# The two routed experts of the last layer on listed tokens, in nine units of 256

### Which function is being tuned?

```python
top1 = jnp.argmax(jax.nn.softmax(xf @ gate_w.T, axis=-1), axis=-1)
one_hot = jax.nn.one_hot(top1, 2, dtype=xf.dtype)
masked = xf[None, :, :] * one_hot.T[:, :, None]
h = jax.nn.relu(jnp.einsum('end,edh->enh', masked, w1) + b1[:, None, :])
expert_out = jnp.einsum('enh,ehd->end', h, w2) + b2[:, None, :]
routing_output = expert_out.sum(axis=0)
shared = jax.nn.relu(xf @ sw1 + sb1) @ sw2 + sb2
x = x + jnp.tanh(g_ffn[1]) * (routing_output + shared)
```

### Which lines change?

The shared expert still runs on all tokens, in four chunks of 8 blocks with no routed blocks among them. The normalized rows are also stored to memory as high and low parts (`h2_rows`), and the tokens with the shared expert's part (`x3_rows`). The gate difference is a one-column product per 128 tokens (`gates`). From its sign a list is made: tokens of expert 0, then those of expert 1, in nine units of 256 places, the unit on the border being listed for both experts, with rows that aren't the unit's own zeroed by a diagonal matrix in the turn. A unit's rows are gathered, turned on TensorE (`turn2`), taken through 8 blocks of 256 columns with weights at an offset read from a register, added to gathered rows of `x3_rows` and scattered to the output. What a token gets from the expert that it isn't routed to, relu(b1) @ w2, is subtracted in the hidden values (`floor2`) and added once for all tokens by `floor_rows`. The feed-forward part has no loops left.

```diff
+STEPS2 = TOK // SU + 1
+FIRST = NC * UB
+LAST = FIRST + STEPS2 * UB
...
+        ROWS_AT = {2: 1, 3: 2, 4: 3, 5: 4, 6: 6, 7: 7}
+        TURN_AT = {2: 2, 3: 3, 4: 4, 5: 5, 6: 7, 7: 8}
+        EVICT_AT = {3: 2, 4: 3, 5: 4, 6: 5, 8: 6, 9: 7}
+        LOW_GATES, HIGH_GATES, RANK, LIST = 6, 10, 12, 19
...
+            def fetch_rows(s):
...
+                for h in range(2):
+                    nc.gpsimd.indirect_dma_start(
+                        out=G2[s % 4][:, h, :], out_offset=None, in_=h2_rows,
+                        in_offset=bass.IndirectOffsetOnAxis(ap=list2[:, 2 * s + h:2 * s + h + 1], axis=0))\
+                        .then_inc(g_loaded[s % 4], 16)
...
+            for s in range(1, STEPS2):
+                if s + 4 < STEPS2:
+                    fetch_rows(s + 4)
+                store_x(s)
+                if s + 3 < STEPS2:
+                    fetch_x(s + 3)
...
+                    step.inc(nc.vector.tensor_scalar(H_hi[:, n % 4, 0:SU], act_s[:, n % 2, 0:SU],
+                                                     floor2[:, k, u:u + 1], None, ALU.subtract))
+                    step.wait()
+                    nc.vector.scalar_tensor_tensor(H_lo[:, n % 4, 0:SU], act_s[:, n % 2, 0:SU], floor2[:, k, u:u + 1],
+                                                   H_hi[:, n % 4, 0:SU], ALU.subtract, ALU.subtract)\
+                        .then_inc(h_split, 1)
...
+            def floor_rows():
...
+                for n in range(2 * UB):
+                    w = slice((UB + n) * 2 * D + D, (UB + n + 1) * 2 * D)
+                    f_hi, f_lo = (f[:, n:n + 1].broadcast_to([P, P]) for f in (floor_hi, floor_lo))
+                    last = three(ps[:, 4, 0:D], f_hi, f_lo, wr_hi[:, w], wr_lo[:, w], n == 0, n == 2 * UB - 1)
...
+            def gates(n):
+
+                for t in (2 * n, 2 * n + 1):
+                    c = slice(t * P, t * P + P)
+                    for k in range(KC):
+                        last = three(ps[:, 2, t:t + 1], hT_hi[:, k, c], hT_lo[:, k, c], gd_hi[:, k:k + 1],
+                                     gd_lo[:, k:k + 1], k == 0, k == KC - 1)
...
-            def difference(c):
-
-                cc = ds(c * CH, CH)
-                for k in range(KC):
-                    last = three(ps[:, 2, :], gd_hi[:, k, :], gd_lo[:, k, :], hT_hi[:, k, cc], hT_lo[:, k, cc],
-                                 k == 0, k == KC - 1)
-                last.then_inc(diff_done, 1)
...
+                    for k in range(KC):
+                        last = three(ps[:, n % 2, 0:SU], block_at(n, at, wr_hi, k, P), block_at(n, at, wr_lo, k, P),
+                                     gT2[:, q % 2, k, :], gT2[:, q % 2, KC + k, :], k == 0, k == KC - 1)
...
+                    k = (n - FIRST) // UB
+                    if u == 0:
+                        pe.wait_ge(y_added, NC + max(k - 1, 0))
+                    tiles, bank = 2, 4 + k % 2
+                    w_hi, w_lo = (block_at(n, at, t, 2, D) for t in (wr_hi, wr_lo))
...
+            at = None
+            for n in range(LAST):
+                if n + 2 == FIRST:
+                    at = expert2()
+                if n + 2 < LAST:
+                    hidden(n + 2, at)
...
+                if n == LOW_GATES:
+                    pe.wait_ge(gd_ready, 1)
+                    pe.wait_ge(x_added, B)
+                    pe.wait_ge(turns[2].lo_done, B - 2)
+                    for k in range(B - 2):
+                        gates(k)
...
+                if n >= FIRST - 4 and (n + 4) % UB == 0 and n + 4 < LAST:
+                    turn2((n + 4 - FIRST) // UB)
+                second(n, at)
```

More of the change, by code:

```diff
@@ new lines, in _, with fetch_x @@
+            x3_flat = x3_rows.rearrange("p t d -> (p t) d")
+            out_flat = out.rearrange("p t d -> (p t) d")
+            def fetch_x(s):
+                if s >= 4:
+                    pool.wait_ge(z_moved[s % 4], IN_BASE + 64 * (s // 4))
+                for h in range(2):
+                    nc.gpsimd.indirect_dma_start(
+                        out=X2[:, s % 4, h, :], out_offset=None, in_=x3_flat,
+                        in_offset=bass.IndirectOffsetOnAxis(ap=list2[:, 2 * s + h:2 * s + h + 1], axis=0))\
+                        .then_inc(z_moved[s % 4], 16)
@@ new lines, in store_x @@
+            def store_x(s):
+                pool.wait_ge(y_added, NC + s + 1)
+                for h in range(2):
+                    nc.gpsimd.indirect_dma_start(
+                        out=out_flat if s else x3_flat,
+                        out_offset=bass.IndirectOffsetOnAxis(ap=list2[:, 2 * s + h:2 * s + h + 1], axis=0),
+                        in_=X2[:, s % 4, h, :], in_offset=None).then_inc(z_moved[s % 4], 16)
+            pool.wait_ge(route_step, LIST_OUT)
+            pool.wait_ge(h_stored, ROWS_BASE + 16 * B)
@@ new lines, in _ @@
+            for s in range(4):
+                fetch_rows(s)
+            pool.wait_ge(x3_stored, 16 * NC)
+            fetch_x(0)
+            fetch_rows(4)
+            store_x(0)
+            pool.wait_ge(z_moved[0], IN_BASE + 64)
+            for s in range(1, 4):
+                fetch_x(s)
+            for s in range(1, STEPS2):
[4 more added lines that the diff above has]
+                    fetch_x(s + 3)
@@ L651, in _ @@
+            for n in range(4):
+                pool.wait_ge(z_moved[n], IN_BASE + 64 * ((STEPS2 - 1 - n) // 4 + 1))
         @block.scalar
@@ L837, in context_hi, with rows2_hi @@
                     .then_inc(c_hi_done, 1)
+            def rows2_hi(n):
+                act.wait_ge(turns[2].rows_ready, n + 1)
+                at = stage_at(n)
+                nc.scalar.activation(H2[:, n, :, 0:D], stage[:, 2 * at:2 * at + 2, :], ACT.Copy)\
+                    .then_inc(r2_hi_done, 1)
             def probabilities_hi(b, n):
@@ L1016, in _, with rows2 @@
                                            ALU.subtract).then_inc(gw_split, 1)
[L1018 to L1022, removed]
+            def rows2(n):
+                at = stage_at(n)
+                before_it = 0 if n == 3 else n if n < 3 else n - 1
+                since(dve, turns[2].turned, before_it)
+                since(dve, r2_lo_done, before_it)
                 for h in range(2):
[L1024 to L1027, removed]
+                    c = 2 * n + h
+                    last = nc.vector.tensor_scalar(stage[:, 2 * at + h, :], X[:, c, :], mean[:, c:c + 1],
+                                                   rstd[:, c:c + 1], ALU.subtract, ALU.mult)
+                last.then_inc(turns[2].rows_ready, 1)
             def turn_lo(t, n, bank):
@@ L1548, in add_switched @@
                                                           tgw[:, 3:4], xt, ALU.mult, ALU.add)
                 last.then_inc(y_added, 1)
[L1551 to L1559, removed]
-                        .then_inc(h_split, 1)
[L1561 to L1573, removed]
-                        turn_rows(turns[2], 2 * c + 2 + TURN_ROWS.index(u), 0)
-                    if u in TURN_LO and not last_chunk(c):
-                        turn_lo(turns[2], 2 * c + 2 + TURN_LO.index(u), 3)
@@ new lines, in diagonals, with turn2_lo @@
+            def diagonals(a, z):
+                for n in range(a, z):
+                    nc.vector.tensor_scalar(diag[:, n, :], identh[:, :], valid[:, n:n + 1], None, ALU.mult)\
+                        .then_inc(route_step, 1)
+            def turn2_lo(k):
+                dve.wait_ge(turns[2].turned, B + k + 1)
+                since(dve, h_done, FIRST + UB * (k - 1))
+                nc.vector.tensor_copy(gT2[:, k % 2, KC:2 * KC, :], ps[:, 2, :].rearrange("p (k n) -> p k n", k=KC))\
+                    .then_inc(turns[2].lo_done, 1)
@@ new lines, in add_routed @@
+            def add_routed(k):
+                dve.wait_ge(d_done, FIRST + UB * k + UB)
+                dve.wait_ge(z_moved[k % 4], IN_BASE + 64 * (k // 4) + 32)
+                xk = one(X2[:, k % 4, :, :])
+                nc.vector.scalar_tensor_tensor(xk, ps[:, 4 + k % 2, :], tgw[:, 3:4], xk, ALU.mult, ALU.add)\
+                    .then_inc(y_added, 1)
+            for n in range(LAST):
+                split(n)
+                if n == 1:
+                    context_lo(B - 1)
+                if n == 4:
+                    add_attention(B - 1)
+                    step.inc(batch_stats(B - 1))
+                    step.wait()
+                    moments(FFN_EARLY, NT)
+                if n == 6:
+                    dve.wait_ge(rstd_ready, 6 + B)
+                for k in range(2, B):
+                    if n == ROWS_AT[k]:
+                        rows2(k)
+                if n in EVICT_AT:
+                    turn_lo(turns[2], EVICT_AT[n], 3)
+                if n < FIRST + UB and n >= UB and n % UB == 0:
+                    add_shared2(n // UB - 1)
+                if n == HIGH_GATES + 1:
+                    second_mask()
+                if n == RANK + 1:
+                    slots2()
+                if n == RANK + 2:
```

(100 more changed lines are left out.)

398 lines of the change are left out of this document (271 added, 127 removed).

### What does the profiler show before the change?

How to read it: one execution, slowest core, us unless ns; L and a number is a source line. 1 busy time by engine, 2 the same in 40 slices (tenths; PEclk the granted TensorE clock), 3 DMA queues, 4 the chain that set the end, 5 groups by cost and what they waited for, 6 DMA issues and landing times.

```text
span 1152.7 us, 23768 instructions
## 1 busy us (share of the span) xinstructions
PE 947.7 (82%) x8314; PEld 689.2 (60%) x8315; DVE 679.5 (59%) x1392; ACT 478.6 (42%) x803; POOL 439.9 (38%) x410
## 2 busy tenths in 40 slices
PE   4365578888888885147998899989988999999998
PEld 3233366777777774115666566666766666666665
DVE  6985877333333334677576856759555655555544
ACT  4668624555455554225343342433543222222221
POOL 4868165555755543784453624521101100000000
PEclk9578579999999997658798987979989999999999
DMA  6355134655454584551211202110000000000000
GB/s 239 92 168 159 53 108 132 225 155 153 139 163 147 150 138 148 190 162 39 70 54 30 74 24 68 46 36 1 11 10 1 1 1 19 1 18 0 19 1 20
DMA packets 48649, 94.05 MB, mean 82 GB/s; under 512 B 7632, under 2 KB 30160, under 8 KB 48464
## 3 DMA queue, kind: packets, MB, share of 16 engines
q1 hardware_dynamic: 34768, 55.52, 14.8%
q0 software_dynamic: 13824, 37.77, 12.7%
HBM read 66.00 MB, written 25.17 MB: 79 GB/s over the span
## 4 chain that ended last, share of the span: by engine, by line
PE 61%; DVE 16%; POOL 9%; issue 8%; ACT 3%; DMA 2%; DVEq 0%; SPq 0%; ACTq 0%; POOLq 0%
PE ps L1590 17%; PE ps L1592 14%; PE ps L1591 14%; POOL HT L586 8%; PE ps L1717 3%; DVE X L1416 3%; PE ps L1881 2%; PE ps L1878 2%; PE ps L1828 1%; DVE nm L1357 1%; PE ps L1825 1%; PE ps L1848 1%; PE ps L1609 1%; PE ps L1858 1%; DVE big L1039 1%
## 5 line engine op out<-in xcount | busy, mean ns | idle before, releaser
L573 POOL DMA_INDIRECT HT<-h_rows,decs x160 | 155.2, 970 | 142.7 <-PE ps L1717 82.8
L586 POOL DMA_INDIRECT HT<-y_rows,slot_of x128 | 135.0, 1054 | 72.1 <-issue 36.0
L1590 PE MATMUL ps<-big,H_hi 128*128 128x256 f16 (+1 forms) x544 | 149.2, 274 | 6.3 <-DVE H_lo L1294 2.8
L1591 PE MATMUL ps<-big,H_hi 128*128 128x256 f16 (+1 forms) x544 | 149.1, 274 | 0.0
L1592 PE MATMUL ps<-big,H_lo 128*128 128x256 f16 (+1 forms) x544 | 148.4, 273 | 0.0
L897 ACT ACTIVATE act_s<-ps,cols 128x512 f32<-128x512 f32 x96 | 65.9, 687 | 176.0 <-PE ps L1592 175.9
L1590 PE MATMUL ps<-stage,big 128*128 128x128 f16 x640 | 134.8, 226 | 3.3 <-issue 2.7
L1592 PE MATMUL ps<-stage,big 128*128 128x128 f16 x640 | 135.4, 227 | 0.0
L1591 PE MATMUL ps<-stage,big 128*128 128x128 f16 x640 | 132.0, 222 | 0.0
L850 ACT ACTIVATE TM<-ps 128x768 f32<-128x768 f32 x64 | 51.9, 810 | 168.8 <-PE ps L1858 168.8
L1557 DVE CAST H_hi<-act_s 128x512 f16<-128x512 f32 x96 | 47.0, 489 | 105.9 <-ACT act_s L897 105.4
(11 more groups left out here) (306 smaller groups left out, 2544.8 us busy)
## 6 DMA issues: line engine op xcount, KB each, us to landing
y_rows<-HT SPq DMA_DIRECT2D x80, 256.0 KB, 2.2
ew_raw<-in_wexp SPq DMA_DIRECT2D x14, 384.0 KB, 3.6
qa<-in_wexp SPq DMA_DIRECT2D x13, 384.0 KB, 3.2
TM<-in_wrest SPq DMA_DIRECT2D x9, 480.0 KB, 3.7
pc_raw<-in_wexp SPq DMA_DIRECT2D x7, 384.0 KB, 3.8
HT<-h_rows,decs POOLq DMA_INDIRECT x160
ew_raw<-in_wrest SPq DMA_DIRECT2D x5, 480.0 KB, 4.0
TM<-in_ctx SPq DMA_DIRECT2D x4, 512.0 KB, 8.7
```

Of the source, the lines that this page charges most:

```text
L573: nc.gpsimd.indirect_dma_start(out=G[:, s % BODY, 2 * D * j:2 * D * j + 2 * D], out_offset=None, in_=h_rows, in_offset=bass.IndirectOffset ...
L586: nc.gpsimd.indirect_dma_start(out=Z[:, (g // 2) * TOP_K + k, :], out_offset=None, in_=y_rows, in_offset=bass.IndirectOffsetOnAxis(ap=slot ...
L1590: nc.tensor.matmul(o, a_hi, b_hi, start=start, stop=False, **kw)
L1591: nc.tensor.matmul(o, a_hi, b_lo, start=False, stop=False, **kw)
```

### How long did it take before?

| | us |
|---|---|
| median of 3 runs | 1152.07 |
| lowest and highest | 1151.72, 1153.0 |
| profiled execution, its own time | 1154.46 |
| span of the profile | 1152.7 |
| TensorE busy | 947.7 (82%) |
| VectorE busy | 679.5 (59%) |
| ScalarE busy | 478.6 (42%) |
| GpSimd busy | 439.9 (38%) |
| mean granted TensorE clock | 0.892 of full speed |

### Did it help?

Change in run time: -4.3%.

| | before | after |
|---|---|---|
| median, us | 1152.49 (1151.72 to 1153.0, 4 runs) | 1105.18 (1093.94 to 1107.65, 4 runs) |
| ratio, 95% interval | | 0.9571 (0.9505 to 0.9638) |
| span of the profile, us | 1152.7 | 1092.2 |
| TensorE busy, us | 947.7 | 880.9 |
| GpSimd busy, us | 439.9 | 504.3 |

The profile after is of its fastest run (1093.94 us). Against it the stages stand as follows, in us, read from the starts of single instructions in the traces: the first exponential of attention, the first relu of the feed-forward part, the last matmul, the end of the span.

The account below looks back on a forecast made before the run. The prediction took TensorE's matmuls to bound the last stage: 77 us off and about 28 on, so 1152 falls by 49 to about 1103 us, between 1089 and 1120, with a chance of 0.93 for faster.

Parts of the forecast that it names:

- the last stage is bound by TensorE's columns: Last stage before the change: TensorE busy 59.41 of 60 us at full clock, so its matmuls are what counts.
- routed blocks and gate difference go: Feed-forward part: 64 routed blocks become 72 of 256 columns, 72 us less; 24 wide gate-difference matmuls go, 5 us.
- the floor row's 48 matmuls: 48 narrow matmuls added on TensorE for the floor row, estimated to cost 5 us.
- 96 one-column gate matmuls: Gate matmuls added on TensorE, each with a weight load, estimated to cost 7 us together.
- the list: TensorE's added work for the list of tokens, estimated to cost 1.5 us.
- 72 small matmuls that turn gathered rows: Small matmuls added on TensorE to turn the gathered rows, estimated to cost 6 us.
- stalls and clock in the first blocks: Ten blocks holding all six remaining turns: VectorE about as loaded as TensorE, gates wait; 5 to 8 us, partly lower clock.
- a scatter instead of a store at the end: End of the kernel: a scatter instead of a plain store, costing perhaps 2 us.
- The rival: Nine units: late memory round trips cost each some 9 us at a falling clock, 1175 us; chance of slower 0.05.

### Why was the prediction right?

The forecast was 1103 us; the changed kernel took 1105.2 us in one set of runs and 1097.2 in another, against 1152.5 and 1151.7. The main cause is the one forecast: the last stage is bound by TensorE's columns, and 64 routed blocks of 512 columns became 72 of 256. From the first relu of the feed-forward part to the end the stage took 268.0 us before, twice alike, and 213.6 and 215.9 us after. By the distances between matmuls, 0.109 us for 256 columns and 0.216 for 512, the routed blocks and the gate difference give back 77.6 us; in the units TensorE was busy for 20.00 of 20 us at full clock.

The smaller terms of the sum were wrong in both directions. The stage changed by -54.4 us in the first profile of the changed kernel and by -52.1 in the second; of that:

| step | forecast, us | measured, us |
|---|---|---|
| routed blocks and gate difference go | -77 | -76.3, by count and distance of the matmuls (1.3 more lie ahead of the first relu) |
| the floor row's 48 matmuls | +5 | 0, in attention |
| 96 one-column gate matmuls | +7 | +2.5 (0.026 each) |
| the list | +1.5 | +0.5 |
| 72 small matmuls that turn gathered rows | +6 | +4.0 (0.056 each) |
| stalls and clock in the first blocks | +5 to +8 | +8.0 and +10.3, what is left of the sum in the two profiles |
| a scatter instead of a store at the end | +2 | +6.9 |

The floor row, the gates, the list and the turns were 12.5 us too dear together, the end 4.9 us and the stalls a few us too cheap. That these errors partly cancel is luck, and so is that one set's median lies 2 us from the forecast: single runs of the changed kernel lie up to 14 us apart.

- The floor row (the constant that all tokens get) was priced as if TensorE had no spare time where these matmuls run, in the first batch of attention. It has: with 45 of the 48 left out, TensorE's next turn started at the same time (560.62 us, and 560.64 with them), and the wait for VectorE ahead of it was 6.15 us instead of 1.25.
- A one-column matmul with its own weights was priced near 0.07 us and took 0.026: 72 of them ran from 914.13 to 916.0 us. The Trainium skill, page "TensorE: Matmul & The Clock Gate", section "Back-to-back issue gap", gives an issue floor of about 25 ns for 1 to 64 columns; the trace agrees.
- The stalls were forecast at the right place (six turns in the first ten blocks, with VectorE as loaded as TensorE) and somewhat too small. In the second profile TensorE waited 3.2 us ahead of a turn and 3.0 ahead of the gates, ran for 6.8 us at the half clock (1.2 of 2.4 GHz), and waited 0.9 and 1.6 us later. The first twelve blocks took 47.0 to 49.4 us in the six profiles that left them as they are. Moving the gates three blocks back made the whole stretch of matmuls 2.6 to 5.0 us shorter; leaving out GpSimd's three bias adds made the first twelve blocks 4.1 to 6.5 us shorter; moving the inverse roots, the gates and the bias adds made the whole stretch 4.8 to 7.1 us shorter.
- What the forecast left out of the stalls is that GpSimd's bias adds, three of which now fall among these blocks, hold up VectorE: a subtraction beside a 2.5 us add took 2.7 instead of 0.69 us, and without the adds no subtraction was slow. The kernel before had such meetings too (a cast of 0.49 us on the mean took 1.75 beside an add of 2.35), but TensorE waited near none of them. The Trainium skill, page "SBUF — State Buffer", section "SBUF: two separate sides", says that VectorE and GpSimd take a shared port pair for a whole instruction, whoever starts first, where VectorE reads two operands from SBUF and GpSimd reads SBUF as well. The trace agrees to about 0.15 us: the slow subtraction starts 0.35 us into the add and ends 0.54 us after it, and one by itself takes 0.69.
- The end was priced by the transfer alone. The last bytes land 4.7 us after the last matmul starts, nearly as soon as in the kernel before (4.3), but then GpSimd's closing drain runs alone for 6.4 us. With the last scatter left out the end was 2.2 us instead of 11.9; with four shared blocks put behind the routed units, so that the drain falls beside them and the plain store, it was 5.8, and the time 1092.0 us.
- The rival, round trips through memory that come late for every unit, didn't come about: TensorE's only wait at a unit's start was 1.3 us, once, for VectorE's last shared add. (Its 1175 us don't follow from its own numbers: nine times 9 us on top of 1103 make 1184.) How near it was another run shows: with one matmul in three left out of the routed blocks a unit fell from 10.9 to 8.7 us, not to the 7.4 of the columns, and it was VectorE (busy 9.1 of 10 us) that stood in the way, not GpSimd's transfers.

What stays open is the spread of the whole time, 1093 to 1108 us for the changed kernel. In the profiles it lies mostly in attention, which the change hardly touches (347.6 to 355.0 us, with 66 to 100 us at the half clock; 348.4 and 351.4 in the kernel before). Longer attention mostly goes with more time at the half clock, but not in strict order (351.1 us had 72, 348.4 us had 79), and no profile of the changed kernel or of a variant fell on a run above 1100.1 us. Why one set had its median at 1105 and another at 1097 is therefore not shown.

With the calmer first blocks and the hidden drain together the kernel took 1086.9 us, 0.9455 of the kernel before (0.9421 to 0.9489).

### What carries over to other kernels?

Count work that is taken away in the currency of the engine that bounds its stage, here columns at 0.109 us per 256, and then look for the next engine: after this change a unit could get only 20% shorter before VectorE bounds it. Price each added piece in the place where it lands, since 48 matmuls were free where TensorE would have waited, and a few waits elsewhere cost 8 to 10 us with the clock. If GpSimd issues the last transfer of a kernel, look past the landing for its closing drain and let other work end last.

### What did the runs show of the hardware?

- GpSimd's closing drain took 6.27 to 6.44 us whenever it came right behind indirect transfers, whatever else was running. In the kernel before, where the last such transfer lay 300 us back, it took 4.29 us, of which 2.24 passed beside GpSimd's last add and 2.05 behind it. It counts as busy on no engine; the span simply goes on.
- One-column matmuls with a new 128 x 128 weight load each followed one another at 0.026 us, below the 0.096 us that the profile gives for one load; 72 matmuls of 128 columns, each with its own load, followed one another at 0.056 us.
- The same 3.2 us wait ahead of a turn was followed by 6.8 us at the half clock in the first profile of the changed kernel, and by none in that of the run with late gates; in the second profile the half clock came only behind the wait at the gates.
- With 45 matmuls left out that had filled a wait, the clock was at its lower level for 23.9 us of the first attention batch instead of 10.2, and the batch took 51.7 us instead of 48.7: fewer matmuls, but a longer batch, in one profile each.
